# A graph-attention and a graph-convolution layer on one core: TensorE branches once around two copies of its program, and the orders of ScalarE and VectorE within a tile are rebuilt

## The chip, the core and the metric

The kernel runs on one core of a Trainium2 chip. The metric is the device time of one execution in microseconds. Times called "us" in views of the profile count from the start of the profiled span. The engines are TensorE (PE; its weight loads are listed as PEld), VectorE (DVE), ScalarE (ACT), GpSimd (POOL) and SyncE (SP, which here only issues DMAs). Each runs its own list of instructions in order; they meet at semaphores alone.

## The reference

Eight batches of 1024 nodes with 256 features pass through an attention layer and a convolution over one graph, each with a residual and a layer norm:

```python
h = x @ W
s1, s2 = h @ a1, h @ a2
e = leaky_relu(s1[:, :, None] + s2[:, None, :], 0.2) * adj
x = layernorm(x + elu(softmax(e, axis=2) @ h + beta * h))
norm_adj = adj * deg_inv_sqrt[:, None] * deg_inv_sqrt[None, :]
x = layernorm(x + norm_adj @ (x @ weight) + bias)
```

x is 8 x 1024 x 256, adj is 1024 x 1024 with entries 0 and 1. All is fp32.

## The kernel before, in words

A batch b is cut into 8 tiles t of 128 nodes, 64 tiles n = 8b + t in all. For a full-precision product each fp32 operand is split into a rounded part (`_hi`) and the remainder (`_lo`), and TensorE does three products of the parts (`product`, L1113 on; the matmuls are at L1120). The rounding is a copy by ScalarE or VectorE, the remainder a subtraction by VectorE or GpSimd.

The work is a pipeline over tiles, written out by hand. Each engine has a function `step(b, half, u, t)`, and `steps` calls it for n from -4 to 71; what stands in `step` and in which sequence is the order of that engine's list. In step n:

- TensorE attends tile n in two halves (24 matmuls into `bank_att`), with fillers in between: in tiles 0 to 3 of a batch two tiles of h of the next batch (`makes_h`, `make_h`, into `bank_pt[1]` and `bank_mix`), in tiles 4 to 7 the product with W1 for the batch before (`times_w1`). Then it transposes the probabilities of tile n+1 (L1157, two groups of four into the two `bank_pt`), and accumulates the convolution of tiles n-2 and n-3 (`add_halves`, L1164, into four `bank_acc`).
- ScalarE does, for tile n+1, the exponential (L621) and the rounding of the transposes (`round_pt`, L628); for tile n the elu's two activations (L692, L695); for tile n+3 the scores (`make_z`, L614); for tile n-1 the layer norm's last step (L708); the rounding of h (`round_h`, L557 and L558) and, in tiles 2 and 3, of the finished accumulation (`round_gt`, L578, 512 columns twice); the output's norm (L564).
- VectorE does, for tile n+2, leaky (`leaky_of`, L868) and the masked row maximum (`mask_and_max`, L877); for tile n+1 `scale_prob` (L852, L855) which releases TensorE's transposes, and `rest_of_pt` (`pt_lo`, L889) which releases the attention of tile n+1; for tile n the elu's end (L898); `rest_of_h` (L825), `rest_of_gt` (L832), the second residual (L843) and the moments of both layer norms (L989 to L1013); and `split_x` (L755), the rounding of the next batch's transposed x into `xs_hi`, in tiles 7, 0, 1 and 2.
- GpSimd does the scaling by the degree (L452), `x1s_lo` (L456), the reciprocal roots and shifts of both norms (L464 to L478), the remainder `xs_lo` (`rest_of_x`, L392), the first residual (L488) and the bias (L494). The buffer `elu` is shared: GpSimd's L452 and L456 use it for tile n-2 before ScalarE's elu of tile n may write it.

`adjT_lo`, the remainder of the transposed adjacency, is zero for entries 0 and 1. ScalarE sums its magnitudes (`check_adjT`), at n = 6 TensorE counts the sums that are not zero (L1266), VectorE turns the count into a flag `need_rest` (L1044, L1046), and TensorE reads it into a register at n = 7 (L1258). Up to n = 6 the matmuls with `adjT_lo` are always done; from n = 7 on each call of `add_halves` has a branch around them (L1209), twice per step at t = 2. For this input they are not executed.

## Time and profile before

| | us |
|---|---|
| median of 3 runs | 512.26 |
| lowest, highest | 512.08, 513.85 |
| the profiled execution | 511.57 |
| its span | 509.8 |
| TensorE busy in the span | 472.0 (93%) |
| VectorE busy | 467.7 (92%) |
| ScalarE busy | 414.7 (81%) |
| GpSimd busy | 384.5 (75%) |
| mean granted clock of TensorE | 0.986 |

In the windows below the columns are the stretch (us from the start), its length, the busy us of PE, PEld, DVE, ACT and POOL with the instructions in brackets, PE's granted clock (1.00 is full speed), the DMA engines' share and GB/s. In a timeline they are start, duration, engine, line, operation, written and read tiles, shape, count, and in brackets the idle time ahead with its releaser.

Busy time counts the records of an engine; neighbouring records of one engine overlap by some 0.1 us, so a sum of records is a little above the time they fill. The kernel is close to full on two engines, so a share of the span says little; what ends each tile's waits has to be read tile by tile.

### The profile page before, as it was taken

What the parts mean: (1) busy time and instruction counts of PE and PEld (TensorE: products, weight loads), DVE (VectorE), ACT (ScalarE), POOL (GpSimd) and SP (SyncE); (2) the same over time, 40 slices, a digit from 0 to 9 for tenths busy, and PEclk for the clock granted to TensorE, in tenths of its full rate; (3) what the DMA queues carried; (4) which work ended last, traced back from release to release, by engine and by line L of the source; (5) the groups of instructions that cost most, each with busy time, mean ns of one, the idle gap of its engine ahead of it and who ended that gap; (6) DMA issues with size and microseconds to landing.
All of it is one profiled execution on the core that took longest, in us unless ns stands there. A gap on an engine that the chain in (4) does not pass through costs nothing.

```text
span 509.8 us, 10359 instructions
## 1 busy us (share of the span) xinstructions
PE 472.0 (93%) x3358; PEld 435.1 (85%) x3358; DVE 467.7 (92%) x1228; ACT 414.7 (81%) x833; POOL 384.5 (75%) x523
## 2 busy tenths in 40 slices
PE   5866889999999999999999999999999999899983
PEld 4755778999998999989998899989998899889963
DVE  5999998999998999999998999999999999999766
ACT  4869987898888978898789978898789978997743
POOL 4554867986789868996789767997789767876643
PEclk9959999999999999999999999999999999999998
DMA  8774222011222221311132212311232011300102
GB/s 283 268 255 81 82 77 83 24 41 22 77 90 84 43 57 50 123 44 23 63 105 83 43 42 64 105 62 22 64 105 84 0 43 64 104 1 2 42 22 103
DMA packets 25049, 38.61 MB, mean 76 GB/s; under 512 B 9377, under 2 KB 9505, under 8 KB 24994
## 3 DMA queue, kind: packets, MB, share of 16 engines
q1 hardware_dynamic: 24994, 37.92, 23.9%
q8 instruction: 29, 0.48, 0.4%
q14 instruction: 26, 0.21, 0.2%
HBM read 29.49 MB, written 8.42 MB: 74 GB/s over the span
## 4 chain that ended last, share of the span: by engine, by line
PE 56%; DVE 19%; POOL 10%; ACT 7%; issue 5%; DMA 2%; SPq 0%; POOLq 0%; ACTq 0%; DVEq 0%
PE bank_att L1120 24%; PE bank_acc L1164 13%; PE bank_mix L1120 9%; PE bank_pt L1157 7%; DVE pt_lo L889 3%; PE bank_pt L1120 2%; DVE score L868 2%; DVE score L877 2%; POOL xs_lo L392 2%; ACT pt_hi L628 2%; POOL elu L452 2%; DMA xT_sb<-xT_d 2%; DVE x L843 2%; POOL x1s_lo L456 1%; POOL o_per_row L464 1%
## 5 line engine op out<-in xcount | busy, mean ns | idle before, releaser
L1120 PE MATMUL bank_att<-h_hi,pt_hi 128*128 128x256 f32 x512 | 147.0, 287 | 9.7 <-DVE pt_lo L889 6.2
L1120 PE MATMUL bank_att<-h_hi,pt_lo 128*128 128x256 f32 x512 | 145.2, 284 | 0.0
L1120 PE MATMUL bank_att<-h_lo,pt_hi 128*128 128x256 f32 x512 | 145.2, 284 | 0.0
L1120 PEld LDWEIGHTS bank_att<-h_hi,pt_hi 128*128 128x128 f32 x512 | 97.4, 190 | 20.3 <-DVE elu L898 8.9
L1120 PEld LDWEIGHTS bank_att<-h_lo,pt_hi 128*128 128x128 f32 x512 | 97.5, 190 | 1.7
L1120 PEld LDWEIGHTS bank_att<-h_hi,pt_lo 128*128 128x128 f32 x512 | 97.6, 191 | 0.0
L868 DVE SCALAR_TENSOR_TENSOR score<-score 128x1024 f32<-128x1024 f32 x64 | 84.7, 1323 | 1.7 <-ACT score L614 1.6
L889 DVE TENSOR_TENSOR pt_lo<-bank_pt,pt_hi 128x512 fp32r<-128x512 f32 x128 | 82.3, 681 | 3.5 <-ACT pt_hi L628 0.8
L456 POOL TENSOR_TENSOR x1s_lo<-elu,x1s_hi 128x256 fp32r<-128x256 f32 x61 | 63.4, 1039 | 23.6 <-ACT x1s_hi L678 18.8
L1157 PE MATMUL bank_pt<-ident,score 128*128 128x128 f32 x512 | 68.6, 276 | 11.6 <-DVE score L855 11.3
L628 ACT ACTIVATE pt_hi<-bank_pt 128x512 fp32r<-128x512 f32 x128 | 72.3, 596 | 7.4 <-PE bank_pt L1157 2.8
L1164 PE MATMUL bank_acc<-adjT_hi,x1s_hi 128*128 128x512 f32 x256 | 77.0, 416 | 1.2 <-DVE x1s_lo L922 0.7
L877 DVE CUSTOM_DVE_ANT_0 score<-score,adj_sb 128x1024 f32<-128x1024 f32 x64 | 77.7, 1214 | 0.1
L692 ACT ACTIVATE elu<-bank_att,per_row 128x256 f32<-128x256 f32 x63 | 29.9, 474 | 58.7 <-PE bank_att L1120 43.4
L614 ACT ACTIVATE score<-s2b,s 128x1024 f32<-128x1024 f32 x64 | 73.8, 1154 | 0.0
L621 ACT ACTIVATE score<-score,per_row 128x1024 f32<-128x1024 f32 x64 | 73.6, 1151 | 0.0
L1164 PE MATMUL bank_acc<-adjT_hi,x1s_lo 128*128 128x512 f32 x256 | 71.4, 395 | 0.0
L1157 PEld LDWEIGHTS bank_pt<-ident,score 128*128 128x128 f32 x512 | 57.6, 141 | 14.3 <-DVE score L855 12.9
L488 POOL TENSOR_TENSOR x<-x,elu 128x256 f32<-128x256 f32 x63 | 46.6, 740 | 28.6 <-DVE elu L898 28.6
L452 POOL TENSOR_TENSOR elu<-x,dis 128x256 f32<-128x256 f32 x61 | 61.6, 1010 | 3.9 <-ACT x L708 2.3
L1164 PEld LDWEIGHTS bank_acc<-adjT_hi,x1s_lo 128*128 128x128 f32 x256 | 48.0, 187 | 11.8
L1164 PEld LDWEIGHTS bank_acc<-adjT_hi,x1s_hi 128*128 128x128 f32 x256 | 43.3, 189 | 7.9 <-DVE x1s_lo L922 1.1
(177 smaller groups left out, 1124.7 us busy)
## 6 DMA issues: line engine op xcount, KB each, us to landing
x<-x_d SPq DMA_DIRECT2D x32, 256.0 KB, 2.8
out_d<-x SPq DMA_DIRECT2D x32, 256.0 KB, 2.0
xT_sb<-xT_d SPq DMA_DIRECT2D x26, 256.0 KB, 2.7
adj_sb<-adj_d SPq DMA_DIRECT2D x8, 512.0 KB, 5.7
adj_sb<-adjT_d SPq DMA_DIRECT2D x7, 512.0 KB, 7.3
s2b<-s_rows_d SPq DMA_DIRECT2D x7, 512.0 KB, 4.3
x<-xT_d SPq DMA_DIRECT2D x6, 256.0 KB, 4.5
x<-adjT_d SPq DMA_DIRECT2D x1, 512.0 KB, 10.5
```

The source lines that it names most:

```text
L452: pool.tensor_tensor(elu[:, :], x1[:, s, :], dis[:, k:k + 1].to_broadcast([P, D]), ALU.mult).then_inc(x1s_done, 1)
L456: pool.tensor_tensor(x1s_lo[:, t % 2, :], elu[:, :], x1s_hi[:, t % 2, :].bitcast(F32), ALU.subtract).then_inc(x1s_split, 1)
L488: pool.tensor_tensor(x1[:, s, :], x1[:, s, :], elu[:, :], ALU.subtract).then_inc(r_done, 1)
L614: nc.scalar.activation(score[:, m % ZR, :], s2b[:, :], ACT.Identity, bias=s12[:, m // T % 2, m % T, 0:1]).then_inc(z_ready, 1)
L621: nc.scalar.activation(z, z, ACT.Exp, bias=neg_max[:, k:k + 1], accum_out=row_sum[:, k:k + 1]).then_inc(exp_done, 1)
L628: nc.scalar.activation(pt_hi[:, 4 * i:4 * i + 4, :], bank_pt[i][:, :].rearrange("p (k q) -> p k q", k=4), ACT.Copy).then_inc(pt_rounded, 1)
L868: dve.scalar_tensor_tensor(out=z, in0=z, scalar=SLOPE, in1=z, op0=ALU.mult, op1=ALU.max).then_inc(leaky_done, 1)
L877: dve.tensor_tensor_reduce(out=z, in0=z, in1=adj_sb[:, m % T, :], scale=1.0, scalar=-3.4e38, op0=ALU.mult, op1=ALU.max, accum_out=row_max[ ...
L889: dve.tensor_tensor(pt_lo[:, 4 * i:4 * i + 4, :], bank_pt[i][:, :].rearrange("p (k q) -> p k q", k=4), pt_hi[:, 4 * i:4 * i + 4, :].bitcas ...
L1120: mm = pe.matmul(bank, lhs[l](p), rhs[r](p), start=first and j == 0, stop=last and j == len(passes) - 1, skip_group_check=skip)
L1157: mm = pe.transpose(bank_pt[i][:, j * P:(j + 1) * P], score[:, (n + 1) % ZR, k * P:(k + 1) * P], ident[:, :])
L1164: mm = pe.matmul(bank_acc[2 * i + c][:, :], l[:, par, c * P:(c + 1) * P], r[:, k, i * HALF:(i + 1) * HALF], start=first and k == 0, stop=l ...
```

## The change

Four things. TensorE reads the flag and branches once, ahead of n = 7, into one of two copies of its remaining program: without and with the matmuls of `adjT_lo`. `split_x` moves from VectorE to ScalarE, where it stands behind the exponential and `round_h` and ahead of the elu. ScalarE's `round_h` goes ahead of `round_gt`, and the second one goes behind both `round_pt`. On VectorE `bn_aggr` of the first norm goes ahead of the output's, the first `rest_of_h` ahead of `scale_prob`, the second ahead of the second `rest_of_pt`, and `negate_inv` behind the first `rest_of_pt`.

```diff
@@ ScalarE
+            def split_x(b, q):
+                m = b * PAIRS + q
+                act.wait_ge(xT_in[q % 2], ((b - 2) * 2 + q // 2 + 1) * 16)
+                act.wait_ge(h_done, 2 * (m - 1))
+                nc.scalar.activation(xs_hi[:, q % 2, :, :], xT_sb[:, q % 2, :, :], ACT.Copy).then_inc(x_rounded, 1)
...
                 if live(b, t, 1):
                     exp_of(n + 1)
+                if makes_h(b, t):
+                    round_h(b + 1, 1 - u, 2 * t, bank_pt[1])
+                if makes_h(b, t) and t < 3:
+                    split_x(b + 1, t + 1)
+                if makes_h(b + 1, 0) and t == 7:
+                    split_x(b + 2, 0)
                 if batch_live(b - 1) and t in (2, 3):
                     round_gt(b - 1, t - 2)
-                if makes_h(b, t):
-                    round_h(b + 1, 1 - u, 2 * t, bank_pt[1])
...
                 if live(b, t, 1):
                     round_pt(n, 0)
+                if live(b, t, 1):
+                    round_pt(n, 1)
                 if makes_h(b, t):
                     round_h(b + 1, 1 - u, 2 * t + 1, bank_mix)
-                if live(b, t, 1):
-                    round_pt(n, 1)
@@ VectorE
                 if live(b, t, 2):
                     leaky_of(n + 2)
+                if live(b, t, -1):
+                    k = (n - 1) % SR
+                    dve.wait_ge(stats_done, n)
+                    dve.bn_aggr(mv[:, k, :], stats[:, k, :]).then_inc(mv_done, 1)
                 if out:
...
                 if live(b, t, -1):
                     k = (n - 1) % SR
-                    dve.wait_ge(stats_done, n)
-                    dve.bn_aggr(mv[:, k, :], stats[:, k, :]).then_inc(mv_done, 1)
+                    dve.wait_ge(mv_done, n)
+                    dve.tensor_scalar(var_eps[:, k:k + 1], mv[:, k, 1:2], EPS, None, ALU.add).then_inc(ve_done, 1)
+                if makes_h(b, t):
+                    rest_of_h(b + 1, 1 - u, 2 * t, bank_pt[1])
                 if out:
                     dve.wait_ge(omv_done, 2 * p + 2)
                     dve.tensor_scalar(o_var_eps[:, two], o_mv[:, :, 1], EPS, None, ALU.add).then_inc(ove_done, 1)
-                if live(b, t, -1):
-                    k = (n - 1) % SR
-                    dve.wait_ge(mv_done, n)
-                    dve.tensor_scalar(var_eps[:, k:k + 1], mv[:, k, 1:2], EPS, None, ALU.add).then_inc(ve_done, 1)
                 if live(b, t, 1):
                     scale_prob(n + 1)
                 if batch_live(b - 1) and t in (2, 3):
                     rest_of_gt(b - 1, t - 2)
-                if makes_h(b, t):
-                    rest_of_h(b + 1, 1 - u, 2 * t, bank_pt[1])
-                if makes_h(b, t) and t < 3:
-                    split_x(b + 1, t + 1)
-                if makes_h(b + 1, 0) and t == 7:
-                    split_x(b + 2, 0)
...
                 if live(b, t):
                     elu_of(n)
-                if live(b, t, 1):
-                    negate_inv(n + 1)
                 if live(b, t, 2):
                     negate_max(n + 2)
                 if live(b, t, 1):
                     rest_of_pt(n, 0)
-                if live(b, t, 1):
-                    rest_of_pt(n, 1)
                 if makes_h(b, t):
                     rest_of_h(b + 1, 1 - u, 2 * t + 1, bank_mix)
+                if live(b, t, 1):
+                    negate_inv(n + 1)
+                if live(b, t, 1):
+                    rest_of_pt(n, 1)
@@ TensorE
-                if n <= 6:
+                if rest:
                     for half in halves:
                         accumulate(x1s_hi, adjT_lo, *half)
-                elif halves:
-                    with pe.If(need_rest_value[0] != 0):
-                        for half in halves:
-                            accumulate(x1s_hi, adjT_lo, *half)
...
-                if n == 7:
-                    pe.wait_ge(need_rest_ready, 1)
-                    need_rest_value.append(pe.value_load(need_rest[0:1, 0:1], min_val=0, max_val=1))
...
-            steps(pe, step)
+            def step_without_rest(b, half, u, t):
+                step(b, half, u, t, rest=False)
+
+            steps(pe, step, last=7)
+            pe.wait_ge(need_rest_ready, 1)
+            need_rest_value = pe.value_load(need_rest[0:1, 0:1], min_val=0, max_val=1)
+            with pe.If(need_rest_value == 0):
+                steps(pe, step_without_rest, first=7)
+            with pe.If(need_rest_value != 0):
+                steps(pe, step, first=7)
```

## Rows read from the trace of the kernel before

**Rows 1.** Windows, batch 4's tiles 0 to 4 and its round.

```profile
261.69:268.97 7.28, 7.19 (x54) 6.52 (x52) 7.28 (x22) 5.88 (x14) 6.88 (x11) 1.00 0.37 110
268.97:276.64 7.67, 7.28 (x53) 6.59 (x53) 6.54 (x17) 6.65 (x16) 7.43 (x8) 1.00 0.44 138
276.64:284.31 7.67, 7.47 (x53) 6.58 (x53) 7.49 (x19) 7.64 (x17) 6.89 (x9) 1.00 0.13 36
284.31:291.42 7.11, 7.11 (x52) 6.75 (x53) 7.08 (x18) 6.20 (x16) 5.24 (x8) 1.00 0.19 37
291.42:298.43 7.01, 7.01 (x54) 6.63 (x52) 6.13 (x16) 5.46 (x10) 5.46 (x8) 1.00 0.06 3
261.69:319.45 57.76, 57.08 (x418) 52.98 (x416) 55.17 (x149) 49.16 (x101) 47.70 (x65) 1.00 0.23 65
```

**Rows 2.** The chain of waits there: start us, us, what.

```profile
257.64 0.41 DVE o_per_row L1009
270.14 0.70 POOL x L488
275.89 0.61 DVE pt_lo L889
281.61 0.11 issue
```

**Rows 3.** TensorE's branches: count, ns min/median/max, first and last start.

```profile
L1209 PEldq COMPARE_BRANCH  x67: 200/207/341, 87.3 to 491.9; - x67
```

**Rows 4.** Timeline of TensorE, tile n=6 and batch 4's tile 3.

```profile
80.42 1.18 PE L1164 MATMUL bank_acc<-adjT_hi,x1s_hi 128*128 128x512 f32 x4
81.44 1.09 PE L1164 MATMUL bank_acc<-adjT_lo,x1s_hi 128*128 128x512 f32 x4
289.47 1.17 PE L1164 MATMUL bank_acc<-adjT_hi,x1s_hi 128*128 128x512 f32 x4
290.48 1.10 PE L1164 MATMUL bank_acc<-adjT_hi,x1s_lo 128*128 128x512 f32 x4
```

**Rows 5.** A window of the start, timelines around n=7, the flag's load.

```profile
50.00:62.00 12.00, 9.22 (x59) 8.02 (x60) 11.90 (x27) 11.05 (x21) 10.11 (x12) 1.00 0.28 96
83.52 0.19 PEld L1120 LDWEIGHTS bank_att<-h_hi,pt_hi 128*128 128x128 f32 x1
83.81 0.14 DVE L1046 TENSOR_SCALAR need_rest<-small 1x1 int32<-1x1 f32 x1
L1258 PEldq TENSOR_LOAD <-need_rest x1: 487/487/487, 86.3 to 86.3; - x1
```

**Rows 6.** The cast of xs on VectorE, and on ScalarE: ns min/median/max.

```profile
L755 DVE CAST xs_hi<-xT_sb x24: 410/430/758, 86.2 to 397.1; 128x512 fp32r<-128x512 f32 x24
L521 ACT ACTIVATE xs_hi<-xT_sb x1: 632/632/632, 12.3 to 12.3; 128x512 fp32r<-128x512 f32 x1
```

**Rows 7.** Timelines of ScalarE, VectorE, GpSimd in tiles 1 and 2.

```profile
272.69 0.39 ACT L558 ACTIVATE h_hi<-bank_pt 128x256 fp32r<-128x256 f32 x1
272.87 0.35 DVE L855 SCALAR_TENSOR_TENSOR score<-beta_ident,per_row,score 128x128 f32<-128x128 f32 x1
279.32 1.09 ACT L578 ACTIVATE gt_hi<-bank_acc 128x512 fp32r<-128x512 f32 x2
281.82 1.22 DVE L877 CUSTOM_DVE_ANT_0 score<-score,adj_sb 128x1024 f32<-128x1024 f32 x1
281.99 2.21 POOL L392 TENSOR_TENSOR xs_lo<-xT_sb,xs_hi 128x512 fp32r<-128x512 f32 x1 [0.54 <-DVE xs_hi L755]
```

**Rows 8.** Timelines of VectorE and GpSimd in batch 7.

```profile
461.23 1.58 DVE L868 SCALAR_TENSOR_TENSOR score<-score 128x1024 f32<-128x1024 f32 x1
461.12 0.61 POOL L452 TENSOR_TENSOR elu<-x,dis 128x256 f32<-128x256 f32 x1
```

**Rows 9.** VectorE behind TensorE's last product, and the loads of xT.

```profile
497.20 0.88 DVE L843 SCALAR_TENSOR_TENSOR x<-bank_mix,dis,x 128x256 f32<-128x256 f32 x2 [0.74 <-PE bank_mix L1120]
xT_sb<-xT_d SPq DMA_DIRECT2D x26, 256.0 KB, 2.7
```

More of the change, by code:

```diff
@@ L748, in _ @@
             dve.memset(row_max[:, :], 0.0)
-            def split_x(b, q):
-                m = b * PAIRS + q
-                dve.wait_ge(xT_in[q % 2], ((b - 2) * 2 + q // 2 + 1) * 16)
-                dve.wait_ge(h_done, 2 * (m - 1))
-                dve.tensor_copy(xs_hi[:, q % 2, :, :], xT_sb[:, q % 2, :, :]).then_inc(x_rounded, 1)
             def project_a():
@@ L1037, in step @@
                     rest_of_pt(n, 0)
+                if makes_h(b, t):
+                    rest_of_h(b + 1, 1 - u, 2 * t + 1, bank_mix)
+                if live(b, t, 1):
+                    negate_inv(n + 1)
                 if live(b, t, 1):
                     rest_of_pt(n, 1)
-                if makes_h(b, t):
-                    rest_of_h(b + 1, 1 - u, 2 * t + 1, bank_mix)
                 if n == 6:
@@ L1191, in _, with add_halves @@
                 make_h(m, [early_part(1, low, m // 2) for low in (False, True)], bank_h1[m])
-            need_rest_value = []
-            def add_halves(b, n, halves):
+            def add_halves(b, n, halves, rest):
                 for k, par, i in halves:
@@ L1241, in filler, with step @@
                     times_w1(q, j, bank_mix)
-            def step(b, half, u, t):
+            def step(b, half, u, t, rest=True):
                 n = b * T + t
@@ L1261, in step @@
                 for halves in (last_tile, this_tile) if t == 2 else (last_tile + this_tile,):
-                    add_halves(b, n, halves)
+                    add_halves(b, n, halves, rest)
                 if n == 6:
```

## The prediction

> **What bounds the kernel now.** I read the windows first, one per tile of a middle round (the round of batch 4, tiles 0 to 4). A tile in which TensorE never waits takes 7.01 us, and four tiles of each such round take that. Tiles 0, 1 and 2 take 7.28, 7.67 and 7.67 us, and tile 3 7.11 [rows 1]. That is 0.27 + 0.66 + 0.66 + 0.10 = 1.7 us lost per round of 57.8, in five rounds (batches 2 to 6), 8.5 us in all. Nothing else in the middle of the kernel can be won without removing a matmul, and the change removes none that is executed. VectorE is busy in 7.28 of 7.28 us in tile 0, ScalarE in 7.64 of 7.67 in tile 2, GpSimd in 7.43 of 7.67 in tile 1: three engines are close behind TensorE [rows 1].
>
> The chain of waits says who causes the loss. It goes through VectorE's work of tile 7 to the write at L1009 (done at 258.05), then stays on GpSimd for 12.8 us without a pause, until its residual L488 ends at 270.84. VectorE takes it from there, and 0.14 us behind its `pt_lo` (275.89 + 0.61) TensorE starts tile 2 at 276.64 [rows 1, 2]. So the first stall of a round is GpSimd's lateness, handed on by VectorE. Tile 2 holds a second one: TensorE stops 0.11 us between its two groups of transposes at 281.61 [rows 2], waiting for `h_lo`, which is late because ScalarE does the two `gt_hi` (279.32 to 280.41) ahead of `h_hi` [rows 7].
>
> **The branch.** 67 compare-and-branch instructions of 207 ns stand on TensorE's queue, 13.9 us in sum [rows 3]. They are hidden: in tile n=6, which has no branch, the second group of four matmuls of `bank_acc` begins 81.44 - 80.42 = 1.02 us behind the first; with a branch between the groups the distance is 290.48 - 289.47 = 1.01 us [rows 4]. The sequencer runs ahead of the array. I cost their removal at 0 (bounds 0 and 13.9 us gained; the pair of rows excludes all but the first). If the cover were gone, as where TensorE starts late, a branch would cost its 0.2 us, but the stalled starts wait for `pt_lo` with the branch long passed.
>
> The one branch that takes their place stands ahead of tile n=7, with its wait and its load. Before, TensorE did the whole attention and the transposes of n=7 ahead of them. Now everything of n=7 is queued behind the wait for VectorE's flag, written at 83.81 + 0.14 = 83.95; the load starts at 86.3 today and the branch ends at 87.3 + 0.34 = 87.6, 1.3 us for load, register operation, check and branch [rows 3, 5]. So n=7 begins about 83.95 + 1.3 + 0.15 = 85.4 instead of 83.52 [rows 5]: **1.8 us lost** (bounds 1.5 and 2.3). From there to the middle of batch 1 TensorE never waits for another engine, so nothing takes it back. The granted clock stays whole through a pause of that length: between 50 and 62 us TensorE is busy for 9.22 of 12 us, idle for 2.8, at a granted clock of 1.00 [rows 5].
>
> At its end the first copy jumps over the second. TensorE's last product is used by VectorE at 497.20, 12.6 us before the span's end of 509.8 [rows 9]; I cost the jump at 0. The trace has no far jump, so its bounds are 0 and a transfer like the nearest row, 2.7 us [rows 9], all under the cover of 12.6 us. The Trainium skill ("Runtime: NRT & Kernel Launch", Instruction fetch mechanics) says that a taken branch to a page of instructions that is not held waits for that page to be fetched. That rule speaks against the change only if the copy that runs is not the next one in memory; it is rival 4.
>
> **The round, walked through.** `xs_hi` leaves VectorE, where it takes 0.41 to 0.76 us, and goes to ScalarE, where a copy of that shape took 0.63 us as a record, and in a row 0.50 to 0.55 (two `gt_hi` in 1.09) [rows 6, 7]. Four per round: VectorE loses about 2.3 us, ScalarE gains 2.1. It stands ahead of the elu, not behind it, despite the few words. In tiles 0 and 1 ScalarE idles for 1.4 and 1.0 us (5.88 of 7.28 and 6.65 of 7.67 busy), ahead of its elu, in tile 7 likewise for lack of the attention's result, so the cast is hidden there; in tile 2 there is no idle [rows 1].
>
> *Tiles 7 and 0.* VectorE is ahead by the casts, but its leaky step waits for GpSimd's residual. What comes earlier is the masked maximum, and GpSimd's small product L467 is held until that ends; I count 0.2 to 0.3 us won for GpSimd. The stall of 0.27 goes.
>
> *Tile 1.* `h_lo` now stands ahead of `scale_prob`. ScalarE's `h_hi` ends at 273.08, and VectorE did `scale_prob` at 272.87 [rows 7]. In the new order it ends at 273.08 + 0.34 + 0.07 + 0.27 = 273.8 by today's ScalarE, 273.4 if ScalarE's elu comes 0.35 us earlier by GpSimd's win. TensorE wants the result 4.27 us into the tile, at 273.24. So a wait of 0.2 to 0.5 us ahead of the transposes takes the place of the one ahead of tile 2; tile 2 starts at about 273.4 + 2.74 = 276.2, not 276.64: **0.4 us won** (bounds 0 and 0.66).
>
> *Tile 2.* ScalarE now has exp, `h_hi`, `xs_hi`, two `gt_hi`: the second `gt_hi` ends 0.35 + 0.50 later than today, less 0.5 by the earlier start, at 280.8; both `gt_lo` follow and end at 281.6. Today they end at 281.1, which is the maximum's start of 281.82 less `h_lo` (0.34) and the cast (0.34 without the overlap of records) [rows 7]. The masked maximum could now go at 281.6. But `xs_hi` is ready early. Today GpSimd waits for it from 281.45, and is then held behind the maximum: its record of 2.21 us ends 1.2 us behind the maximum's end at 283.04, so 1.2 is the work [rows 7]. Now it goes half a microsecond earlier than 281.45, from 280.95 to about 282.2, ahead of the maximum. The two exclude each other: a leaky step issued at 461.23 during GpSimd's 461.12 to 461.73 took 1.58 us, against 1.22 for the masked maximum of the same width [rows 7, 8]. Then the maximum starts at 282.2, and adding 1.15 + 0.40 + 0.06 + 0.61 + 0.14 tile 3 starts at 284.6, against 284.31 today. Without the exclusion it would be 284.0. Tile 4 follows 7.01 us behind: 291.6 or 291.0, against 291.42 [rows 1]. So a round loses 0.2 or wins 0.4. No row shows the maximum itself held; the nearest is the one with the leaky step, which has the same kind of operands, and so I take a loss of **0.1 us per round**, 0.5 in five. The Trainium skill ("SBUF — State Buffer", Who interferes with whom) says that a VectorE instruction with two inputs in SBUF and a GpSimd instruction that reads SBUF exclude each other, and whichever is issued first holds the ports for its whole length. By that rule the masked maximum is held as well and the five rounds lose 1.0 us.
>
> *The rest.* `negate_inv` behind `pt_lo` of the first half lets TensorE in 0.06 us earlier only where it waits for `pt_lo`; `h_lo` ahead of the second `pt_lo` delays that by 0.34 us, under 2.1 us of attention and product. `bn_aggr` moved ahead of the output's costs GpSimd's start at most 0.1 us. `split_x` on ScalarE also waits for its DMA, with exp done and only the elu's group behind it; xT landed 2.7 us after issue [rows 9], a tile earlier. Batches 1 and 7: 0, within 0.3 us either way.
>
> **Sum.** 1.8 + 0.5 = 2.3 us slower. The profiled execution took 511.57 us (span 509.8), so 513.9; it lies 0.7 below the median of three, 512.26, by which it would be 514.6. I predict 514.2.
>
> **Rivals.**
> 1. *The reordering works as a whole.* The stalls of tiles 0 to 3 vanish: 5 x 1.7 - 1.8 = 6.7 us faster, 505.6; with half of them gone, 2.4 faster, 509.8. For it: VectorE is the last releaser at all these starts [rows 2] and loses 2.3 us of work. Against it: GpSimd's 12.8 us hold the first start, and nothing of those is removed.
> 2. *Slower: `xs_lo` gets ahead of the masked maximum.* If GpSimd's 1.2 us holds the maximum for most of its length in one tile of every round, and the delay of ScalarE by 0.5 us in tile 2 reaches tile 4, each of six rounds (batches 1 to 6) is 0.6 to 1.0 us longer: 1.8 + 6 x 0.8 = 6.6 slower, 518.9. It decides once the maximum is ready more than 0.6 us ahead of `xs_lo`'s end. Against it: five tiles of slack at 7.01 follow.
> 3. *The 67 branches do cost*, wholly: 513.9 - 13.9 = 500. The two distances of [rows 4] speak against it.
> 4. *The one branch costs more.* The copy for zero is not what the sequencer has at hand and a fetch of 2.7 us comes on top: 516.9. The order in the code (zero first) speaks against it.
>
> **How the numbers follow.** A difference of 0.5% (2.6 us) is what can be told from none. Forecast 0.46 (same 0.37, slower 0.09); rival 1 0.23 (faster 0.21, same 0.02); rival 2 0.18, slower; rival 3 0.03, faster; rival 4 0.10 (slower 0.09, same 0.01). Together faster 0.24, same 0.40, slower 0.36. Range 507.5 to 518.5: it leaves out rival 3, the better half of rival 1 (about 0.08) and the worse half of rival 2 (0.08).
>
> **What would show it.** In the profile after: a gap of 1.8 us on TensorE ahead of n=7, none elsewhere from branches; tiles 4 to 7 of a round still 7.01 us (a shorter one would prove the branches had a price); tile 1 with TensorE's gap ahead of the transposes, released by `scale_prob`; in tile 2 a masked maximum recorded longer than 1.21 us, with GpSimd's `xs_lo` ahead of it and no longer 2.2 us. Rounds clearly under 57.3 us would make the prediction wrong by rival 1, above 58.4 by rival 2.

## The result

| | us |
|---|---|
| before, median of 9 runs | 512.13 (511.29 to 514.70) |
| after, median of 9 runs | 515.80 (514.15 to 517.80) |
| ratio | 1.0069, 95% interval 1.0053 to 1.0085 |
| the profiled execution after | 517.42, span 515.6, clock 0.979 |

The change makes the kernel 0.69% slower, 3.5 us by the ratio. I had predicted 514.2, 2.3 us slower, and had given "no change that can be told" the largest chance. The time lies in the range, but the loss passes the half per cent that I had called the bound of "no change".

**The middle of the kernel.** Windows of the changed kernel: batch 4's tiles 0 to 4, its round, and the round of batch 3 (columns as in [rows 1]).

```profile
266.92:274.23 7.31, 7.25 (x53) 6.67 (x52) 6.98 (x22) 6.90 (x16) 6.74 (x11) 1.00 0.37 110
274.23:281.77 7.54, 7.25 (x54) 6.68 (x52) 6.14 (x16) 7.04 (x17) 7.30 (x9) 1.00 0.44 139
281.77:289.50 7.73, 7.22 (x53) 6.53 (x52) 7.38 (x16) 7.70 (x17) 5.86 (x8) 1.00 0.13 37
289.50:296.69 7.19, 7.19 (x53) 6.60 (x53) 6.96 (x18) 6.43 (x16) 4.31 (x7) 1.00 0.11 37
296.69:303.78 7.09, 7.09 (x54) 6.72 (x53) 6.32 (x17) 5.38 (x10) 5.78 (x9) 1.00 0.06 1
208.63:266.92 58.29, 57.24 (x418) 53.04 (x416) 53.62 (x145) 51.32 (x105) 45.57 (x65) 1.00 0.21 64
```

Against [rows 1] the tiles went from 7.28, 7.67, 7.67, 7.11, 7.01 to 7.31, 7.54, 7.73, 7.19, 7.09. Batch 4's round is 266.92 to 324.80, 57.88 us, 0.12 more than 57.76. VectorE has lost work (7.28 to 6.98 in tile 0), ScalarE has gained it (5.88 to 6.90), and TensorE waits as long as before, only elsewhere. Batches 3 and 6 have rounds of 58.3 us instead of 57.8.

**Where it waits.** Timeline of the changed kernel in tiles 0 to 2: start, duration, engine, line, operation, tiles, shape, count, idle time ahead with its releaser.

```profile
270.29 0.42 DVE L829 TENSOR_TENSOR h_lo<-bank_pt,h_hi 128x256 fp32r<-128x256 f32 x1 [0.32 <-ACT h_hi L558]
277.94 0.42 DVE L829 TENSOR_TENSOR h_lo<-bank_pt,h_hi 128x256 fp32r<-128x256 f32 x1 [0.24 <-ACT h_hi L558]
278.35 0.57 DVE L859 SCALAR_TENSOR_TENSOR score<-beta_ident,per_row,score 128x128 f32<-128x128 f32 x1
278.98 1.09 PE L1157 MATMUL bank_pt<-ident,score 128*128 128x128 f32 x8 [0.29 <-DVE score L859]
285.63 1.29 DVE L836 TENSOR_TENSOR gt_lo<-bank_acc,gt_hi 128x512 fp32r<-128x512 f32 x2 [0.20 <-ACT gt_hi L578]
285.93 1.28 POOL L392 TENSOR_TENSOR xs_lo<-xT_sb,xs_hi 128x512 fp32r<-128x512 f32 x1
286.84 1.45 DVE L881 CUSTOM_DVE_ANT_0 score<-score,adj_sb 128x1024 f32<-128x1024 f32 x1
```

In tiles 0 and 1 VectorE stands 0.32 and 0.24 us at `h_lo`, waiting for ScalarE, with `scale_prob` (L859) queued behind; TensorE gets the probabilities 0.29 us late in tile 1. Of these 0.29 us most come from `scale_prob` itself: its record is 0.57 us long instead of 0.35 in [rows 7], because it now starts while GpSimd is at `x1s_lo` (278.04 to 278.77); more on this under f2_xs_on_vector. In tile 2 GpSimd's `xs_lo` (285.93 + 1.28 = 287.21) starts ahead of the masked maximum. The maximum is recorded at 1.45 us and ends at 288.29, 1.08 behind `xs_lo`'s end; in [rows 7] it took 1.22, and it was `xs_lo` that was held (2.21 us). Three of rounds 2 to 6 have such a record (1.44, 1.45, 1.44). The chain of waits ahead of tile 3 (start, us, what):

```profile
284.59 0.52 ACT xs_hi L609
285.12 0.49 ACT gt_hi L578
285.63 1.29 DVE gt_lo L836 x2
286.92 1.37 DVE score L881
288.75 0.61 DVE pt_lo L893
```

In [rows 2] the chain came into VectorE from GpSimd's residual, ahead of tile 2; now it comes in ahead of tile 3, through ScalarE's new cast and its `gt_hi`. In the chain of the whole span ScalarE has 14% (7% before) and GpSimd 4% (10% before).

**Ahead of n=7.** Timeline, and the lines of the flag's load, of the branch into the copies and of the jump at the end of the first copy (ns min/median/max, first and last start), of the changed kernel.

```profile
86.92 0.14 DVE L1046 TENSOR_SCALAR need_rest<-small 1x1 int32<-1x1 f32 x1
88.23 0.36 PE L1120 MATMUL bank_att<-h_hi,pt_hi 128*128 128x256 f32 x1 [1.53 <-issue]
```

```profile
L1275 PEldq TENSOR_LOAD <-need_rest x1: 487/487/487, 87.1 to 87.1; - x1
L1275 PEldq FUSED_REGOPS  x1: 165/165/165, 87.7 to 87.7; - x1
L1276 PEldq COMPARE_BRANCH  x1: 92/92/92, 88.0 to 88.0; - x1
L1278 PEldq COMPARE_BRANCH  x1: 3347/3347/3347, 505.0 to 505.0; - x1
```

The flag is there at 87.06, the load starts at once, and TensorE at 88.23: 1.17 us from flag to matmul, a gap of 1.53 in all. Tile n=6 takes 8.33 us instead of 6.75: 1.58 us. The last line is the jump over the second copy: it takes 3.35 us (3.42 in e1_branch_once and 3.37 in e4_branch_mid, below), where no other branch of TensorE takes more than 0.34. TensorE has its last matmuls queued by then, and the other engines work on to 515.6, so it costs no time here.

**Why the profiled executions differ by more than the medians.** Their spans differ by 5.8 us: 0.7 before tile n=0, 2.3 in tiles n=0 and 1, 1.6 ahead of n=7, 1.3 in rounds 1 to 6, nothing after. The first two are no part of the change, as far as the runs show. In that execution `adjT` landed late, ScalarE's rounding of it waited 1.95 us (0.77 before), GpSimd's `adjT_lo` with it, and VectorE's leaky step was recorded at 3.33 us beside it (2.16 before). Such delays come and go with the execution: tile n=1 takes 6.19 us, as before, in ten of the twelve runs below and 7.0 in two, and in e3_no_branch, whose start is the code of before, tile n=2 takes 9.10 instead of 7.69.

**The long rounds.** Twice in the profiled execution ScalarE's cast stood for a transfer:

```profile
220.73 0.63 ACT L609 ACTIVATE xs_hi<-xT_sb 128x512 fp32r<-128x512 f32 x1 [1.11 <-DMA xT_sb<-xT_d]
221.26 0.46 ACT L703 ACTIVATE elu<-bank_att,per_row 128x256 f32<-128x256 f32 x1
```

These are in tile 1 of batches 3 and 6, whose rounds take 58.29 and 58.30 us. The elu is ready, but queued behind the wait.

### The profile page after: what moved, and what is told of

It is laid out like the page before. It is cut to its first block, busy times and chain, and to the rows that moved or that the text cites. A ratio compares the mean times of both kernels' runs of the same rounds, so it can differ in the third digit from the quotient of the medians.

```text
span 515.6 us, 10294 instructions
## 1 busy us (share of the span) xinstructions
PE 473.1 (92%) x3358; PEld 436.0 (85%) x3358; DVE 460.9 (89%) x1204; ACT 427.5 (83%) x857; POOL 371.7 (72%) x523
## 4 chain that ended last, share of the span: by engine, by line
PE 52%; DVE 18%; ACT 14%; issue 7%; POOL 4%; DMA 3%; SPq 1%; POOLq 0%; ACTq 0%; DVEq 0%
PE bank_att L1120 23%; PE bank_acc L1164 12%; PE bank_mix L1120 9%; PE bank_pt L1157 7%; ACT pt_hi L635 3%; DMA xT_sb<-xT_d 3%; DVE score L881 3%; DVE gt_lo L836 2%; ACT score L628 2%; DVE pt_lo L893 2%; DVE score L872 2%; ACT x L564 2%; ACT x L719 1%; ACT x1s_hi L685 1%; DVE h_lo L829 1%
## 5 line engine op out<-in xcount | busy, mean ns | idle before, releaser
L893 DVE TENSOR_TENSOR pt_lo<-bank_pt,pt_hi 128x512 fp32r<-128x512 f32 x128 | 86.6, 683 | 6.1 <-ACT pt_hi L635 5.8
L456 POOL TENSOR_TENSOR x1s_lo<-elu,x1s_hi 128x256 fp32r<-128x256 f32 x61 | 72.2, 1184 | 24.5 <-ACT x1s_hi L685 19.6
L635 ACT ACTIVATE pt_hi<-bank_pt 128x512 fp32r<-128x512 f32 x128 | 69.4, 592 | 8.2 <-PE bank_pt L1157 3.7
L452 POOL TENSOR_TENSOR elu<-x,dis 128x256 f32<-128x256 f32 x61 | 50.0, 820 | 4.1 <-ACT x L719 3.4
```

Of the source, the lines that this page charges most:

```text
L452: pool.tensor_tensor(elu[:, :], x1[:, s, :], dis[:, k:k + 1].to_broadcast([P, D]), ALU.mult).then_inc(x1s_done, 1)
L456: pool.tensor_tensor(x1s_lo[:, t % 2, :], elu[:, :], x1s_hi[:, t % 2, :].bitcast(F32), ALU.subtract).then_inc(x1s_split, 1)
L635: nc.scalar.activation(pt_hi[:, 4 * i:4 * i + 4, :], bank_pt[i][:, :].rearrange("p (k q) -> p k q", k=4), ACT.Copy).then_inc(pt_rounded, 1)
L893: dve.tensor_tensor(pt_lo[:, 4 * i:4 * i + 4, :], bank_pt[i][:, :].rearrange("p (k q) -> p k q", k=4), pt_hi[:, 4 * i:4 * i + 4, :].bitcas ...
```

## The experiments

The ratio of each kernel is that to the kernel before, timed beside it; the changed kernel's 1.0069 was measured apart from the others. "Sum" is the time of rounds 1 to 6 in the profiled execution, from the start of tile 0 of batch 1 to that of batch 7; "tiles" are tiles 0 to 3 of batch 4.

| run | ratio, 95% interval | sum | tiles |
|---|---|---|---|
| before | 1 | 345.80 | 7.28, 7.67, 7.67, 7.11 |
| after | 1.0069, 1.0053 to 1.0085 | 347.11 | 7.31, 7.54, 7.73, 7.19 |
| e1_branch_once | 1.0032, 1.0015 to 1.0050 | 345.78 | 7.30, 7.67, 7.68, 7.12 |
| e2_orders | 1.0019, 1.0003 to 1.0034 | 347.93 | 7.31, 7.56, 7.71, 7.19 |
| e3_no_branch | 0.9995, 0.9976 to 1.0013 | 345.64 | 7.30, 7.68, 7.67, 7.11 |
| e4_branch_mid | 1.0014, 0.9998 to 1.0030 | 347.03 | 7.30, 7.57, 8.02, 7.19 |
| f1_scale_first | 1.0098, 1.0071 to 1.0125 | 350.77 | 7.03, 7.75, 8.85, 7.11 |
| f2_xs_on_vector | 1.0112, 1.0085 to 1.0139 | 351.53 | 7.46, 7.88, 7.88, 7.46 |
| f3_xs_alone | 1.0014, 0.9996 to 1.0033 | 346.81 | 7.03, 7.86, 7.69, 7.08 |
| f4_xs_behind_elu | 1.0014, 0.9995 to 1.0033 | 346.78 | 7.31, 7.57, 7.48, 7.47 |
| g1_lo_tile0 | 0.9976, 0.9962 to 0.9991 | 344.80 | 7.03, 7.40, 7.12, 7.08 |
| g2_lo_tiles012 | 1.0080, 1.0061 to 1.0099 | 348.56 | 7.03, 7.40, 7.57, 7.61 |
| g3_orders_lo_tile0 | 1.0033, 1.0020 to 1.0045 | 347.18 | 7.31, 7.29, 7.93, 7.17 |
| h1_lo_tile0_xs_late | 1.0057, 1.0038 to 1.0076 | 348.21 | 7.03, 7.41, 8.54, 7.11 |

### e1_branch_once: the one branch alone

The kernel before with the changed TensorE part, `add_halves` with `rest` and the single `pe.If` ahead of n=7; ScalarE and VectorE as before.

> The kernel before with TensorE's part of the change alone. Theory A (the 67 branches are hidden behind the array's queue, and the single branch costs because the matmuls of n=7 stand behind VectorE's flag, its load and the branch): 1.6 us slower than before, a gap of 1.5 us on TensorE ahead of n=7, all rounds as before. Theory B (the second copy of the program slows TensorE's instruction supply all along): more than 2.5 us slower, with tiles 4 to 7 of a round above 7.01 us. Theory C (branches cost and the entry does not): faster by 1 us or more.

1.0032 is 1.6 us. Tile n=6 takes 8.33 us here too, and its gap is the same:

```profile
85.76 0.36 PE L1120 MATMUL bank_att<-h_hi,pt_hi 128*128 128x256 f32 x1 [1.53 <-issue]
```

The rounds are those of before. So the branch costs its entry, and nothing else that isn't hidden.

### e2_orders: the rebuilt orders alone

The changed kernel with TensorE's part of before (67 branches, flag read inside n=7).

> The changed kernel with TensorE's part of the kernel before: ScalarE and VectorE alone are changed. Theory A: the rounds are 0.2 us longer each, 1 to 2 us in all, and the rest of the measured 3.7 us is the entry branch. Rival: the orders cost 0.5 us or less, and what the profiled execution lost in tiles n=0 and 1 (2.3 us) is the scatter of one execution, since no list of an engine differs there: then the branch has to explain more than 2.5 us.

1.0019, 1.0 us slower; rounds 2 to 6 take 57.88 us twice and 58.27 to 58.73 three times, so the sum of this one profiled execution is 2.1 us above that of before. Tile n=6 is back at 6.75. The parts add to 0.51%, against 0.69% for the whole; the intervals allow it, but what the missing 0.9 us would be, if it is anything, stays open.

### e3_no_branch: do the 67 branches cost?

The branch and the load of the flag removed; the products with `adjT_lo` from n=7 on are left out altogether (they aren't executed for this input anyway).

```diff
-                elif halves:
-                    with pe.If(need_rest_value[0] != 0):
-                        for half in halves:
-                            accumulate(x1s_hi, adjT_lo, *half)
...
-                if n == 7:
-                    pe.wait_ge(need_rest_ready, 1)
-                    need_rest_value.append(pe.value_load(...))
```

> The kernel before with no branch at all from n=7 on and without the load of the flag; the remainder of the adjacency, zero here, is not multiplied there. Theory A: the same time as before within 0.5 us, tiles 4 to 7 still 7.01 us. Theory C (a branch costs its 207 ns somewhere): up to 13.9 us faster.

0.9995, and tiles in which TensorE never waits still take 7.01 us; the sum is 0.16 us below that of before. The 67 branches were free.

### e4_branch_mid: the branch behind the work of n=7

The changed kernel, with the attention and the transposes of n=7 ahead of the branch and only its convolution in the two copies.

```diff
             steps(pe, step, last=7)
+            attention(0, 0, 7)
             pe.wait_ge(need_rest_ready, 1)
             need_rest_value = pe.value_load(need_rest[0:1, 0:1], min_val=0, max_val=1)
             with pe.If(need_rest_value == 0):
-                steps(pe, step_without_rest, first=7)
+                convolution(0, 7, False)
+                steps(pe, step_without_rest, first=8)
... (the copy for a flag that is not zero likewise)
```

> The changed kernel with its single branch moved inside step n=7, behind the attention and the transposes, where the load stood before; the two copies begin with the accumulation of n=7. Theory A: 1.6 us faster than the changed kernel, so 1 to 2 us slower than before, with no gap ahead of n=7. Theory B: no faster than the changed kernel by more than 0.5 us.

1.0014 instead of 1.0069, tile n=6 at 6.75 us: the place of the branch is what its price hangs on. What is left is the orders' loss, as in e2_orders. The difference from the changed kernel is 2.8 us, though, not the 1.6 that I had expected and that tile n=6 accounts for; like the 0.9 us above, the other 1.2 stay open.

### f1_scale_first: `scale_prob` back ahead of the first `h_lo`

On the kernel of e2_orders, where `scale_prob` stood behind:

```diff
-                if makes_h(b, t):
-                    rest_of_h(b + 1, 1 - u, 2 * t, bank_pt[1])
                 if out:
...
                 if live(b, t, 1):
                     scale_prob(n + 1)
+                if makes_h(b, t):
+                    rest_of_h(b + 1, 1 - u, 2 * t, bank_pt[1])
```

> The changed kernel's orders without its branch, and on VectorE scale_prob put back ahead of the first h_lo. Read against the run of all orders without the branch (ratio 1.0019, rounds 1 to 6 together 347.9 us in its profiled execution, against 345.8 of the kernel before). Theory 'h_lo ahead of scale_prob costs in tiles 0 and 1': the gaps of 0.24 to 0.29 us ahead of TensorE's transposes of tiles 0 and 1 go; rounds 1 to 6 come to 346.2 to 347.2 us, the time 1 to 1.5 us under that run, ratio about 0.999. Rival 'ScalarE's later work in tile 2 is the cause': the gaps of tile 1 move to another place, the rounds stay at 347.5 to 348.3 us, ratio 1.001 to 1.003.

Both theories missed. TensorE's gaps ahead of the transposes went, as expected, and tile 0 took 7.03 us instead of 7.31, but tile 1 took some of it back (7.75 against 7.56), and tile 2 grew by 1.1 us. Timeline of tile 2:

```profile
283.88 1.29 POOL L392 TENSOR_TENSOR xs_lo<-xT_sb,xs_hi 128x512 fp32r<-128x512 f32 x1
284.19 2.06 DVE L881 CUSTOM_DVE_ANT_0 score<-score,adj_sb 128x1024 f32<-128x1024 f32 x1
```

The maximum is issued 0.31 us behind `xs_lo` and stands for nearly all of it: it ends at 286.25, 1.08 behind `xs_lo`'s end, and was recorded at 2.06 instead of 1.22 us.

### f2_xs_on_vector: the orders without the cast

`split_x` back on VectorE at its old place, the other orders of the change kept (TensorE as before).

> The changed kernel's orders without its branch, and the rounding of xs back on VectorE, at its old place. Theory 'the cast on ScalarE gets GpSimd's xs_lo ahead of the masked maximum and ScalarE's gt_hi later in tile 2': the masked maximum of tile 2 is recorded at about 1.22 us again and no 1.45, xs_lo again with a record of about 2.2 us; ScalarE's row for tile 2 falls from 7.04 to about 6.5 busy; rounds 1 to 6 sum 0.5 to 1.5 us less than with it (347.9). Rival 'the cast is what the reordering gains by, the orders are what loses': VectorE is later by 0.5 us in tiles 0 to 2, the rounds sum to 348.5 or more, ratio 1.003 to 1.005.

The rival was right in sign, and too small: 1.0112. Rounds without a late transfer take 58.8 us, against 57.88 with the cast on ScalarE. So the orders alone cost 1.0 us a round (57.77 before), and the cast on ScalarE takes 0.9 of it back. Windows of its tiles 0 and 1:

```profile
263.62:271.08 7.46, 7.24 (x54) 6.68 (x52) 7.44 (x22) 6.19 (x15) 7.06 (x11) 1.00 0.32 108
271.08:278.96 7.88, 7.25 (x54) 6.69 (x52) 6.70 (x18) 6.66 (x16) 7.64 (x9) 1.00 0.41 134
```

The masked maximum was never held here (1.21 us, `xs_lo` 2.20 again), and yet the rounds are longer: the held maximum is not what the orders lose by. The timeline of tile 1 shows another instruction that is held:

```profile
275.24 0.72 POOL L456 TENSOR_TENSOR x1s_lo<-elu,x1s_hi 128x256 fp32r<-128x256 f32 x1
275.33 0.78 DVE L855 SCALAR_TENSOR_TENSOR score<-beta_ident,per_row,score 128x128 f32<-128x128 f32 x1
276.17 1.09 PE L1157 MATMUL bank_pt<-ident,score 128*128 128x128 f32 x8 [0.63 <-DVE score L855]
```

In the kernel before, `scale_prob` was issued at 272.87, its record was 0.35 us long [rows 7], and GpSimd's `x1s_lo` began as it ended. With `h_lo` ahead of it `scale_prob` is issued 0.09 us behind `x1s_lo`, its record is 0.78 us, and it ends 0.15 us behind `x1s_lo`'s end. TensorE waits for it 0.63 us in tile 1 and 0.22 us in tile 0, and waited for it in neither before. That is 0.85 us of waiting, in a round that is 1.0 us longer; by an estimate from these records, 0.2 us of it would be left without the hold. No run isolates this, but f1_scale_first agrees: with `scale_prob` first its record in tile 1 is 0.35 us and the wait is gone.

### f3_xs_alone: the cast without the orders

The kernel before with `split_x` on ScalarE, behind `round_gt` and `round_h` and ahead of the elu.

> The kernel before with one edit: the rounding of xs on ScalarE, behind gt_hi and h_hi and ahead of the elu; all other orders as before. Theory 'the loss of the rounds comes from the orders, the cast by itself wins a little on VectorE': rounds 1 to 6 sum to 344.5 to 345.8 us (before 345.8), ratio 0.997 to 1.000. Rival 'the cast is the loss': the masked maximum of tile 2 lies over xs_lo and is recorded at 1.4 us or more, tile 2 is longer by 0.2 to 0.4 us in each round, the rounds sum to 347 us or more, ratio 1.002 to 1.004.

Four of rounds 2 to 6 take 57.67 to 57.70 us, 0.1 less than before; one takes 58.93, and batch 1 57.15 instead of 56.68. The sum, 346.81 us, lies between the two theories: the cast by itself wins its 0.1 us and loses more in single rounds. The ratio, 1.0014, doesn't tell it from no change. Windows of batch 4's tiles 0 and 1 and of batch 5's round, and the timeline of that round's tile 1 and of batch 4's:

```profile
262.12:269.15 7.03, 7.03 (x53) 6.67 (x52) 6.85 (x21) 6.49 (x15) 6.65 (x9) 1.00 0.39 114
269.15:277.01 7.86, 7.64 (x53) 6.58 (x52) 6.11 (x16) 6.90 (x17) 7.60 (x9) 1.00 0.43 133
319.81:378.74 58.93, 57.30 (x418) 53.08 (x416) 55.24 (x145) 51.23 (x105) 47.13 (x65) 1.00 0.21 64
```

```profile
332.08 0.64 ACT L609 ACTIVATE xs_hi<-xT_sb 128x512 fp32r<-128x512 f32 x1 [1.22 <-DMA xT_sb<-xT_d]
271.40 0.43 DVE L997 BATCH_NORM_STATS2 moments<-x 128x6 f32<-128x256 f32 x1 [1.54 <-POOL x L488]
```

Two things are seen. The stall of tile 0 goes (7.03), and tile 1 takes it over (7.86): VectorE stands 1.54 us for GpSimd, which has worked without a pause since tile 7. And the long round has the cast waiting for its transfer. In its tile 2 the masked maximum was recorded at 2.28 us, as in batch 1 (2.22); in the other rounds' tile 2 it wasn't held.

### f4_xs_behind_elu: the cast behind the elu

The kernel of e2_orders with the two `split_x` calls moved behind the elu's two activations.

> The changed kernel's orders without its branch, and the rounding of xs on ScalarE moved from ahead of the elu's two activations to behind them. Theory 'xs_lo early ahead of the masked maximum costs in tile 2, and the cast delays ScalarE's gt_hi and relu': xs_lo of tile 2 starts behind the masked maximum, whose record is 1.22 us again; rounds 1 to 6 sum to 346.5 to 347.5 (347.9 with it ahead). Rival 'GpSimd is what matters': xs_lo, a microsecond later, makes GpSimd's x1s_lo and L467 later, tiles 1 and 3 lengthen, rounds sum to 348.5 or more, ratio 1.003 or more.

The masked maximum is free (1.22 us at 283.38, `xs_lo` behind it at 283.97), no cast waits for a transfer, and all of rounds 2 to 6 take 57.92 to 58.03 us, none 58.2 or more. Tile 2 falls to 7.48, tile 3 rises to 7.47. The sum of 346.78 us is within the first theory's span, but what tile 2 wins tile 3 loses, which it hadn't said.

### g1_lo_tile0: one remainder from GpSimd to VectorE

If GpSimd's chain holds tiles 0 and 1, work has to leave it. On the kernel of f3_xs_alone:

```diff
@@ GpSimd
-                if makes_h(b, t) and t < 3:
+                if makes_h(b, t) and t in (1, 2,):
                     rest_of_x(b + 1, t + 1)
@@ VectorE, at the end of step
+                if makes_h(b, t) and t in (0,):
+                    rest_of_x_by_vector(b + 1, t + 1)
```

> The kernel before with xs_hi on ScalarE, and of the four xs_lo of a round the one issued in tile 0 is computed by VectorE at the end of that tile instead of by GpSimd (1.29 us there); nothing else moved. In the run with xs_hi alone moved, VectorE idles 1.54 us in tile 1 for GpSimd's residual L488, which stands behind that xs_lo. Theory 'GpSimd's uninterrupted chain from tile 7 to tile 1 sets tiles 0 and 1 together, whatever VectorE's order': the idle time shrinks to under 0.3 us, tile 1 falls from 7.87 to 7.1 to 7.3 us, rounds 2 to 6 from 57.7 to 56.9 to 57.3, the time is 509 to 510.5 us, ratio 0.994 to 0.997. Rival 'VectorE itself is full': its added 0.6 us pushes pt_lo, tile 1 stays at 7.6 or more, rounds 57.6 to 58.2, ratio 1.000 to 1.004.

Timelines of batch 4's tile 1 and of batch 5's tiles 1 and 2; then windows of batch 4's tile 2, its round, batch 5's round and its tile 2:

```profile
269.76 0.89 DVE L764 TENSOR_TENSOR xs_lo<-xT_sb,xs_hi 128x512 fp32r<-128x512 f32 x1
270.57 0.41 DVE L1003 BATCH_NORM_STATS2 moments<-x 128x6 f32<-128x256 f32 x1
330.96 0.64 ACT L609 ACTIVATE xs_hi<-xT_sb 128x512 fp32r<-128x512 f32 x1 [1.16 <-DMA xT_sb<-xT_d]
338.76 1.27 POOL L392 TENSOR_TENSOR xs_lo<-xT_sb,xs_hi 128x512 fp32r<-128x512 f32 x1 [0.66 <-ACT xs_hi L609]
338.91 2.21 DVE L887 CUSTOM_DVE_ANT_0 score<-score,adj_sb 128x1024 f32<-128x1024 f32 x1
```

```profile
276.51:283.63 7.12, 7.12 (x54) 6.57 (x53) 7.00 (x18) 7.09 (x17) 6.88 (x9) 1.00 0.16 40
262.08:318.74 56.66, 56.66 (x418) 53.11 (x417) 54.69 (x146) 51.13 (x105) 47.25 (x64) 1.00 0.22 66
318.74:377.55 58.81, 57.19 (x417) 53.09 (x416) 55.90 (x146) 51.18 (x105) 45.88 (x64) 1.00 0.20 64
333.88:342.39 8.51, 7.48 (x52) 6.59 (x53) 8.25 (x18) 8.48 (x19) 5.48 (x9) 1.00 0.11 31
```

VectorE's wait of 1.54 us is gone, and three of rounds 2 to 6 take 56.7 to 56.8 us, 1.1 less than before: TensorE is busy for 56.66 of 56.66. So GpSimd's lateness was what held the round. The other two take 58.7 and 58.8, in both of which the cast of tile 1 waited (1.04 and 1.16 us) for xT, after which `xs_lo` of tile 2 came 0.15 us ahead of the masked maximum (recorded at 2.22 and 2.21). The ratio is 0.9976, 0.9962 to 0.9991: the interval leaves out 1, but the gain is 1.2 us, half of what I had called the least that can be told, where 1.1 us in each of five rounds would be 5.5.

### g2_lo_tiles012 and g3_orders_lo_tile0: more of it, and with the new orders

In the first, the condition on VectorE is `t in (0, 1, 2,)` and GpSimd's call is gone; the second is the edit of g1_lo_tile0 on the kernel of e2_orders.

> As the run with one xs_lo on VectorE, with those of tiles 1 and 2 there as well. Theory 'GpSimd's chain': a further gain in tile 2, of which some is lost since VectorE has 0.33 us idle there and gets 0.6: rounds 2 to 6 within 0.4 us of those of the run with one, ratio 0.992 to 0.998. Rival 'VectorE full from tile 2 on': tiles 2 and 3 lengthen by 0.3 to 0.6 us each against the run with one, ratio 0.999 to 1.004.

> All orders of the changed kernel without its branch (1.0019 when timed), and the xs_lo of tile 0 on VectorE. If GpSimd's chain is what the new orders could not get round, the same edit helps here too: VectorE's wait for L488 in tile 1 goes, the gaps ahead of TensorE's transposes of tile 1 shrink since h_lo and scale_prob both come earlier, rounds 2 to 6 fall from about 58.1 to 57.1 to 57.5, ratio 0.995 to 0.999. If the loss of the new orders lies in ScalarE (gt_hi behind h_hi and xs_hi, late for gt_lo), tile 2 takes what tile 1 gives: rounds stay at 57.8 or more, ratio 1.000 or more.

With three remainders on VectorE tiles 2 and 3 grow by 0.45 and 0.53 us each over g1_lo_tile0: the rival's size, and the time, 1.0080, is beyond its range; VectorE has room in tile 1 alone. With the new orders tile 1 falls to 7.29: `x1s_lo` comes earlier, `scale_prob` isn't held (0.33 us), and TensorE doesn't wait for it. Tile 2 takes most of it back (7.93 against 7.71 in e2_orders):

```profile
280.99 1.29 DVE L842 TENSOR_TENSOR gt_lo<-bank_acc,gt_hi 128x512 fp32r<-128x512 f32 x2 [0.23 <-ACT gt_hi L578]
281.49 1.29 POOL L392 TENSOR_TENSOR xs_lo<-xT_sb,xs_hi 128x512 fp32r<-128x512 f32 x1
282.19 1.67 DVE L887 CUSTOM_DVE_ANT_0 score<-score,adj_sb 128x1024 f32<-128x1024 f32 x1
```

ScalarE's `gt_hi`, behind `h_hi` and the cast, is late, so that the masked maximum starts 5.05 us into the tile, as in e2_orders; and it is held longer, with a record of 1.67 us instead of 1.44, which is the 0.22 us. The same edit gives 1.0 us a round in the old orders (56.7 against 57.7 in f3_xs_alone) and almost nothing in the new ones.

### h1_lo_tile0_xs_late: can the wait for the transfer be hidden?

On g1_lo_tile0, the cast of tile 1 moved behind the elu.

```diff
@@ ScalarE
-                if makes_h(b, t) and t < 3:
+                if makes_h(b, t) and t in (0, 2):
                     split_x(b + 1, t + 1)
...  (behind the elu's two activations)
+                if makes_h(b, t) and t == 1:
+                    split_x(b + 1, t + 1)
```

> The kernel before with xs_hi on ScalarE and the xs_lo of tile 0 on VectorE (timed at 0.9976), and one edit more: in tile 1 ScalarE's cast stands behind the elu's two activations instead of ahead of them. There two of its rounds took 58.76 us and the other three 56.7 to 56.8; in the two long ones the cast of tile 1 waited 1.04 and 1.16 us for the transfer of xT, and the elu, which was ready, was queued behind it. Theory 'the late transfer, with the elu queued behind the wait, makes the long rounds': all rounds 2 to 6 take 56.6 to 56.9 us, no cast waits, time 506.5 to 508 us, ratio 0.988 to 0.992. Rival 'the long rounds have another cause, as the masked maximum held by xs_lo in tile 2 (2.21 us there)': two rounds stay above 58, ratio 0.996 to 0.999. A third, 'xs_lo of tile 1 comes later by the move and holds the maximum of tile 2': all rounds 57.1 to 57.5, ratio 0.993 to 0.996.

All three numbers missed, though the third theory had the sign of it: the masked maximum of tile 2 is held in each of them. No cast waits any more, and yet each of rounds 2 to 6 takes 58.14 to 58.21 us, by tile 2 at 8.54. Timeline of batch 3's tiles 1 and 2:

```profile
217.59 0.51 ACT L706 ACTIVATE elu<-elu,small 128x256 f32<-128x256 f32 x1
218.00 0.62 ACT L609 ACTIVATE xs_hi<-xT_sb 128x512 fp32r<-128x512 f32 x1
224.88 1.28 POOL L392 TENSOR_TENSOR xs_lo<-xT_sb,xs_hi 128x512 fp32r<-128x512 f32 x1 [0.31 <-ACT xs_hi L609]
225.26 1.99 DVE L889 CUSTOM_DVE_ANT_0 score<-score,adj_sb 128x1024 f32<-128x1024 f32 x1
```

From its elu on ScalarE has no idle time up to the end of the next tile, so 0.62 us put there goes through to tile 2's `gt_hi`, `h_hi` and cast; its only idle time is ahead of that elu, where the cast had stood. VectorE's maximum then comes 0.38 us behind `xs_lo` instead of 0.12 ahead (281.07 and 281.19 in g1_lo_tile0), and is held for 0.75 to 0.78, in each of these rounds (its record is 1.97 to 1.99 us). It starts 5.29 us into tile 2 instead of 4.56; this 0.73 and the hold are the 1.5 us by which the round is longer.

## Why the prediction was right and wrong, step by step

- **The 67 branches: 0.** Right, by e3_no_branch.
- **The one branch: 1.8 us.** 1.58 in the trace, 1.6 timed alone. The way (flag, load, register operation, branch, matmul behind them) is as predicted; the term was 0.2 us too large (0.3 by its own figures, which give 1.88), since the branch took 0.09 us where I had put 0.34. That is the longest of the 67, not the first, which took 0.23.
- **The jump at the end, and rival 4: 0.** Right in time. At the entry TensorE starts 0.14 us behind a branch of 0.09 us, so rival 4's fetch didn't come. At the end the jump over the second copy does take 3.35 us, more than the 2.7 that I had given as its upper bound, but it lies under cover: from tile 0 of batch 7 to the span's end it is 74.6 us, 74.8 before. The cover is smaller than I had written. At 497.20 VectorE uses the first of the last products, not the last; TensorE's last matmul ends at 501.4 (507.3 after), 8.4 us before the span's end and not 12.6. The Trainium skill ("Runtime: NRT & Kernel Launch", Instruction fetch mechanics) says that a taken branch to a page of instructions that is not held waits for its fetch. The 3.35 us agree with that; that they are a fetch is not shown by itself.
- **"The stall of 0.27 goes" (tile 0).** Wrong. It went with the cast alone (7.03, f3_xs_alone), but I had overlooked that `h_lo` ahead of `scale_prob` waits for `h_hi` in tile 0 as it does in tile 1: 0.32 us.
- **Tile 1: a wait ahead of the transposes, 0.4 us won.** The wait came (0.29 us, released by `scale_prob`), but tiles 0 and 1 together won 0.10 us, from 14.95 to 14.85. One reason shows in the trace: I had counted `scale_prob` at 0.27 us, and it was held by GpSimd's `x1s_lo`, with a record of 0.57 us instead of 0.35. I had looked for that exclusion at the masked maximum only. In batch 4 of before, after, f1, f3 and f4, which have the same work on GpSimd, the two tiles take 14.78 to 14.95 us, in f2 15.34; with 1.29 us less on GpSimd they take 14.43 (g1). I had written that GpSimd's 12.8 us without a pause lie ahead of the first stall, and didn't draw the conclusion: none of these orders gets round it.
- **Tile 2: `xs_lo` ahead of the masked maximum, which is held.** Right as a mechanism: `xs_lo` at 1.28 us, no longer 2.2, the maximum at 1.45, and in f1_scale_first and h1_lo_tile0_xs_late at 2.06 and 1.99, each time ending 1.08 us behind `xs_lo`. The rule of the Trainium skill that I had weighed ("SBUF — State Buffer", Who interferes with whom) is borne out by these records for this form of instruction too. Its price in the changed kernel is small, since `xs_lo` is nearly through when the maximum is issued: 0.24 us in three rounds. Where it is issued early in `xs_lo`, it is 0.8 to 1.1 us, and in f3, g1 and h1 all of rounds 2 to 6 above 58 us have it in tile 2 (one, two, five), and none below has. But it isn't what the round lost by: tile 3 began 0.04 us earlier in its round than before, not 0.3 later. The 0.12 us come from tiles 3 and 4, in which TensorE stands idle for no other engine and which I had at 7.01 us each: they take 7.19 and 7.09, 0.08 more each than before; the cause stays open.
- **"The rest": 0.** Here is the largest error, and it doesn't show in the sum. The orders without the cast cost 1.0 us a round (f2_xs_on_vector), and the cast gives 0.9 back, where in the old orders it gives 0.1. That the net agrees (0.1 us a round; 0.12 measured in the undisturbed rounds) is luck: it came from terms of which none was right. None of them held the exclusion of `scale_prob` behind `h_lo`; in f2_xs_on_vector TensorE waits 0.85 us a round there. What each of the other reorderings costs stays open.
- **`split_x` also waits for its DMA: 0.** Wrong, and the largest part of what the rounds lost more than I had forecast. I had taken the median of the landings, 2.7 us, and "only the elu's group behind it". Twice in six rounds xT was late. On VectorE in the kernel before this cost a wait of 0.67 and 0.49 us and rounds 0.2 and 0.05 us longer; on ScalarE it cost 1.11 and 1.13 us, and rounds of 58.3 instead of 57.9. That is 0.8 us, against 0.3 before. With 0.12 in each of five rounds and 0.2 in batch 1 it makes the 1.3 us by which rounds 1 to 6 got longer.

That the wait makes the round long is argued, not shown. The two come together in after, e2, f3, g1, g2 and g3. In g2, where no `xs_lo` is on GpSimd in tile 2 and the maximum isn't held there, rounds 2 and 5 with waits of 1.07 and 0.93 us take 59.0 and 58.9, the others 57.7 to 57.8; f4_xs_behind_elu has neither. But a wait does not always cost: in f3's batch 2 a wait of 0.92 us, in f1's batches 2 and 5 waits of 1.05 and 1.07 and in e4's batch 6 one of 0.50 went with no longer round. There the elu of tile 1 came 0.03 to 0.17 us later only, as it otherwise waits for GpSimd's `x1s_lo`; in the long rounds of after it came 0.67 later. Nor is it the only cause of a long round: those of 58.27 in e2_orders and of 58.19 in e4_branch_mid had no wait, but a maximum held to 1.75 and 1.76 us in tile 2. h1_lo_tile0_xs_late, meant to prove it, made a new stall instead.

Rival 2's sign (rounds above 58.4) didn't come, nor rival 1's (below 57.3). The forecast of 2.3 us was made of 1.8 + 0.5; measured are 1.6 + 1.3 in the trace and 3.5 [2.7 to 4.4] in time.

## What to carry to other kernels

A branch around two copies of a program saves nothing where the sequencer runs ahead of the array, and costs the way from flag to first instruction wherever it stands ahead of work that doesn't need the flag; put it behind that work. The jump over the other copy can take microseconds and needs cover. Before orders are rebuilt, follow the chain to the engine that has no pause: moving one remainder of 1.29 us away from GpSimd won 1.2 us, where the new orders lost time. Judge where to put a wait for a transfer by what stands behind it in the rare late case, not by the median. And where two engines exclude each other, look at every instruction that an edit moves: a few tenths of a microsecond decide which engine is held, so that the gain of an edit can't be read from its own size.

## What the runs showed of the hardware

- The masked maximum on VectorE (two inputs of 1024 columns in SBUF) issued during a GpSimd subtraction of 512 columns is recorded up to 1.1 us longer and ends 1.08 us after it (1.079 to 1.085 in all 30 such records of these runs), whether it was issued 0.09 (f3), 0.15 (g1), 0.31 (f1), 0.38 (h1) or 0.91 us (after) behind it. `scale_prob` (two inputs of 128 columns) issued during GpSimd's `x1s_lo` is recorded at 0.57 to 0.78 us instead of 0.35 and ends 0.14 to 0.15 us after it (after, f2).
- A register load of a flag written by VectorE, a register operation and a branch took 1.17 us from the flag's write to TensorE's first matmul; the branch itself took 92 ns, where the 67 short ones had a median of 207 [rows 3]. The jump over the whole second copy took 3.35 to 3.42 us (after, e1, e4).
- xT's transfers of 256 KB land 2.7 us after issue at the median. In g1_lo_tile0 the one of a round with a waiting cast, issued at 326.82, landed after 4.1 us. The store issued just ahead of it (326.43) was slow too: the reload of its buffer could start only at 330.34, 3.9 us later, against 2.1 us (213.01 to 215.06) in a round without a wait. Why they are slow in two rounds of six stayed open.
